# A decoder layer on one core: the first two convolution contexts prepared inside attention's last iterations

**Trace summary.** One profiled execution on the slowest core, in us unless ns is written; L12 is line 12 of the kernel. 1 busy time (PEld: TensorE's weight loads), 2 busy tenths in 40 slices (PEclk: granted clock), 3 DMA queues, 4 the chain that ended last, 5 costly groups with the idle time before them and its releaser, 6 DMA issues.

```text
span 2620.7 us, 42741 instructions
## 1 busy us (share of the span) xinstructions
PE 2506.5 (96%) x14856; PEld 2126.6 (81%) x14856; DVE 1096.2 (42%) x1977; ACT 1135.9 (43%) x2836; POOL 713.0 (27%) x675
## 2 busy tenths in 40 slices
PE   6999999999969999996999999999999999999998
PEld 5778788788849899995888888888888888888887
DVE  4555655555548898884312111221222112211221
ACT  3676766666656666664322222222222222222222
POOL 3444344343427788780000000000840000000000
PEclk8999999999989999997999999999999999999999
DMA  6575657566634555555311101110321011101100
GB/s 144 86 125 88 120 89 113 101 108 109 97 85 131 158 174 169 169 153 173 129 57 65 65 12 53 65 65 16 128 99 65 16 49 65 65 21 44 65 17 17
DMA packets 129940, 233.65 MB, mean 89 GB/s; under 512 B 12312, under 2 KB 20792, under 8 KB 129824
## 3 DMA queue, kind: packets, MB, share of 16 engines
q1 hardware_dynamic: 125104, 223.12, 35.2%
q0 software_dynamic: 2560, 8.39, 1.0%
q10 hardware_dynamic: 2160, 0.53, 0.1%
HBM read 131.18 MB, written 50.50 MB: 69 GB/s over the span
## 4 chain that ended last, share of the span: by engine, by line
PE 53%; DMA 0%; DVE 0%; ACT 0%; SPq 0%; issue 0%; DVEq 0%; ACTq 0%
PE moe_bank L744 18%; PE moe_bank L746 18%; PE moe_bank L745 18%; DMA w_stage<-in_w 0%; DVE w_lo L1373 0%; ACT L1317 0%; SPq L1240 0%; SPq L1244 0%; DVE x_rows L1404 0%; ACT w_hi L1303 0%; DVE h_lo L1387 0%; SPq L1232 0%; ACT hid L1317 0%; ACT h_hi L1321 0%; DVE tile_sum L1336 0%
## 5 line engine op out<-in xcount | busy, mean ns | idle before, releaser
L1387 DVE TENSOR_TENSOR h_lo<-hid,h_hi 128x512 fp32r<-128x512 f32 x256 | 183.1, 715 | 1075.6 <-ACT h_hi L1321 1075.6
L1317 ACT ACTIVATE hid<-moe_bank,b_cols 128x512 f32<-128x512 f32 x256 | 176.6, 690 | 1021.9 <-PE moe_bank L746 1021.9
L744 PE MATMUL moe_bank<-z_hi,w_hi 128*128 128x512 f32 x1024 | 399.1, 390 | 3.0 <-DVE w_lo L1373 3.0
L744 PE MATMUL moe_bank<-w_hi,h_hi 128*128 128x512 f32 x1024 | 398.5, 389 | 0.9 <-DVE h_lo L1387 0.9
L746 PE MATMUL moe_bank<-z_hi,w_lo 128*128 128x512 f32 x1024 | 398.8, 389 | 0.0
L745 PE MATMUL moe_bank<-z_lo,w_hi 128*128 128x512 f32 x1024 | 398.8, 389 | 0.0
L746 PE MATMUL moe_bank<-w_hi,h_lo 128*128 128x512 f32 x1024 | 398.4, 389 | 0.0
L745 PE MATMUL moe_bank<-w_lo,h_hi 128*128 128x512 f32 x1024 | 398.3, 389 | 0.0
L744 PEld LDWEIGHTS moe_bank<-z_hi,w_hi 128*128 128x128 f32 x1024 | 192.6, 188 | 43.2 <-issue 3.0
L744 PEld LDWEIGHTS moe_bank<-w_hi,h_hi 128*128 128x128 f32 x1024 | 192.2, 188 | 41.1 <-DVE h_lo L1387 1.3
L745 PEld LDWEIGHTS moe_bank<-z_lo,w_hi 128*128 128x128 f32 x1024 | 192.7, 188 | 40.0
(11 more groups left out here) (180 smaller groups left out, 4692.0 us busy)
## 6 DMA issues: line engine op xcount, KB each, us to landing
q_stack<-r_hi SPq DMA_DIRECT2D x64, 256.0 KB, 5.0
k_stack<-r_hi SPq DMA_DIRECT2D x64, 256.0 KB, 6.1
z_hi<-zT_d SPq DMA_DIRECT2D x16, 1024.0 KB, 7.6
z_lo<-zT_d SPq DMA_DIRECT2D x16, 1024.0 KB, 9.5
x_rows<-x_d SPq DMA_DIRECT2D x16, 1024.0 KB, 8.3
x_in<-in_x SPq DMA_DIRECT2D x16, 512.0 KB, 4.7
q_stack<-r_lo SPq DMA_DIRECT2D x32, 256.0 KB, 6.8
k_stack<-r_lo SPq DMA_DIRECT2D x32, 256.0 KB, 7.9
```

Of the source, the lines that this page charges most:

```text
L744: pe.matmul(out, lhs[0], rhs[0], start=first, stop=False)
L1317: act.activation(hid[:, j % 2, :], h_bank[j % 4][:], ACT.Gelu_apprx_tanh, bias=b1_cols[:, e, j:j + 1]).then_inc(h_bank_free, 1)
L1387: dve.tensor_tensor(h_lo[:, j % 2, :], hid[:, j % 2, :], h_hi[:, j % 2, :].bitcast(F32), ALU.subtract).then_inc(h_low, 1)
```

**Old kernel.**

- time, median of 3 runs: 2618.99 us (2616.6 to 2621.91)
- the profiled execution: its time, its span: 2622.41 us, 2620.7 us
- TensorE busy (PE): 2506.5 us, 96% of the span
- VectorE, ScalarE, GpSimd busy: 1096.2, 1135.9, 713.0 us
- last matmul of attention starts: at 765.46 us
- memory set by the convolution's block: from 769.03 us
- first `conv_y` matmul starts: at 787.95 us
- `yT_lo` on VectorE (L481), 64 times: shortest 483, median 485, longest 1658 ns
- the busy shares of TensorE, 770 to 780 and 780 to 790 us: 1.70 and 3.93 of 10 us
- granted TensorE clock there: 0.50 of full speed in both

**Reference program.**

```
x = x + attention(layernorm(x))           # x: 16 x 256 x 512, 16 heads of 32, causal, rotary, with Wqkv, bqkv, Wo, bo
x = x + xattn(ctx, ctx, layernorm(x))     # ctx: 16 x 256 x 512, head_dim 8, so 32 heads
x = x + ffn(layernorm(x))                 # 8 experts, 2 chosen for all tokens by summed router logits, DFF 2048

def xattn(k, v, q, ssm_kernel, D, head_dim):         # k = v = ctx
    kv = einsum('bhil,bhjl->bijhl', k_, v_)          # products of every pair of a head's 8 rows
    y = irfft(rfft(kv, 2L) * rfft(ssm_kernel, 2L))[..., :L]    # causal convolution along L = 512
    out = y + kv * D
    return einsum('bijhl,bhil->bjhl', out, q_)       # contracted with the normalised x
```

**Change tried.** The buffers that heads 0 and 1 need for their contexts are allocated ahead of attention (`Ahead`), at addresses that overlap the projection weights `wT_hi` and `wT_lo`, which are read for the last time in iteration 15. In iteration 16 the contexts of heads 0 and 1 are loaded, turned (slots 3 and 9), copied and squared by ScalarE (slots 4 and 10) and multiplied by VectorE (slots 5 and 11). ScalarE makes `kv_hi` of head 0 in slot 7 of iteration 16, GpSimd its `kv_lo` in slot 5 of iteration 17. The tap bands of head 0 and the gate's rows are loaded at the end of iteration 16's queue on SyncE. The convolution leaves these pieces out (`prepared`), and TensorE runs block column 0 of head 0 at the start of step -1 instead of at its end.

```diff
+class Ahead:
+    def __init__(self, nc, ctx):
...
+        with nc.sbuf_tensor("wT_hi", [P, KT, 3 * C], F32R) as w_hi, nc.sbuf_tensor("wT_lo", [P, KT, 3 * C], F32R) as w_lo:
+            self.wT = w_hi, w_lo
+        self.kv_hi, self.kv_lo = (sb(f"kv_{w}0", [P, KT, PAIR], F32R)[:] for w in ("hi", "lo"))
+        self.pairs = [sb(f"pairs{i}", [P, KT, PAIR])[:] for i in range(2)]
+        self.kT = sb("kT", [P, KT, KX])[:]
+        self.ctx_rows = sb("ctx_rows", [P, C])[:]
+        self.taps_hi, self.taps_lo = (sb(f"taps_{w}0", [P, C], F32R)[:] for w in ("hi", "lo"))
+        self.gate_rows = sb("gate_rows", [P, C + 2 * P])[0:CI, 0:C]
...
@@ attention
+        ahead_bank = g_bank[1]
 @block.sync
+            def load_ctx(h):
+                src = ctx_in[:, h * CI:(h + 1) * CI, :].rearrange("b i c -> i b c")
+                sp.dma_start(ahead.ctx_rows, src).then_inc(S["ctx_loaded"], 16)
             def body(b0, b1, b2, b3):
+                if b2 and not b1:
+                    sp.wait_ge(qk_done, 4 * B)
+                    sp.wait_ge(v_done, 2 * B)
+                    load_ctx(0)
                 if b3:
                     row3 = sp.snap(b3.n)
                     ge(sp, x_mid_stored, b3.n * 32)
...
                         sp.dma_start(xm[t * P:(t + 1) * P, row3, :], x_res[:, t, :]).then_inc(x_mid_stored, 16)
                 if b1:
                     stack_up(b1, 2)
+                if b2 and not b1:
+                    sp.wait_ge(taps_stored, 32)
+                    for w, dst in ((0, ahead.taps_hi), (1, ahead.taps_lo)):
...
+                        sp.dma_start(dst.bitcast(F32), band).then_inc(ahead.taps_loaded, 16)
+                    sp.dma_start(ahead.gate_rows, gate_w).then_inc(S["gate_loaded"], 16)
+                    sp.wait_ge(S["ctx_turned"], 1)
+                    load_ctx(1)
 @block.gpsimd, for s in range(12)
+                    if s == 5 and not b2 and b3 and not b1:
+                        pool.wait_ge(S["kv_hi_done"], 1)
+                        pool.tensor_tensor(ahead.kv_lo, ahead.pairs[0], ahead.kv_hi.bitcast(F32), ALU.subtract).then_inc(S["kv_lo_done"], 1)
 @block.scalar, for s in range(12)
                     if b2:
                         exps(b2, s)
+                    if b2 and not b1:
+                        if s == 4:
+                            context_out(0)
+                        if s == 7:
+                            pairs_high()
+                        if s == 10:
+                            context_out(1)
+            def context_out(h):
+                act.wait_ge(S["ctx_turned"], h + 1)
+                ge(act, S["pairs_done"], h * 2)
+                src = ahead_bank[:].rearrange("p (k t) -> p k t", k=KT)
+                act.activation(ahead.kT[:, :, 0:P], src, ACT.Copy).then_inc(S["kT_out"], 1)
+                act.activation(ahead.kT[:, :, P:KX], src[:, :, 0:64], ACT.Copy).then_inc(S["kT_out"], 1)
+                act.activation(ahead.pairs[h][:, :, PAIR_AT[0]:PAIR_AT[0] + P], src, ACT.Square).then_inc(S["squares_done"], 1)
+            def pairs_high():
...
+                act.activation(ahead.kv_hi, ahead.pairs[0], ACT.Copy).then_inc(S["kv_hi_done"], 1)
 @block.vector, for s in range(12)
+                    if b2 and not b1 and s in (5, 11):
+                        context_pairs((5, 11).index(s))
 @block.tensor
+            def turn_context(h):
+                pe.wait_ge(S["ctx_loaded"], 16 * h + 16)
+                if h == 0:
+                    pe.wait_ge(qk_out, 4 * B)
+                    pe.wait_ge(v_out, 2 * B)
+                else:
+                    pe.wait_ge(S["squares_done"], h)
+                    pe.wait_ge(S["pairs_done"], 2 * h)
+                for k in range(KT):
+                    ins = pe.transpose(ahead_bank[:, k * P:(k + 1) * P], ahead.ctx_rows[:, k * P:(k + 1) * P], ident[:])
+                ins.then_inc(S["ctx_turned"], 1)
                     general(s, b1, b3)
+                    if b2 and not b1 and s in (3, 9):
+                        turn_context((3, 9).index(s))
                     if s < 3 and b3:
                         values(b3, s + 9)
                     if s >= 3 and b2:
                         values(b2, s - 3)
@@ convolution
+def prepared(head, count):
+    return isinstance(head.n, int) and head.n < count
 @block.sync
-            sp.dma_start(gate_rows[:], gate_w).then_inc(S["gate_loaded"], 16)
...
-                if split:
+                if split and not prepared(split, 1):
...
-                    ge(sp, S["ctx_turned"], early.n)
-                    src = ctx_in[:, bass.ds(h * CI, CI), :].rearrange("b i c -> i b c")
-                    sp.dma_start(ctx_rows[:], src).then_inc(S["ctx_loaded"], 16)
+                    if not prepared(early, 2):
+                        ge(sp, S["ctx_turned"], early.n)
+                        src = ctx_in[:, bass.ds(h * CI, CI), :].rearrange("b i c -> i b c")
+                        sp.dma_start(ctx_rows[:], src).then_inc(S["ctx_loaded"], 16)
                     ge(sp, S["mid_normed"], early.n - 1)
                     sp.dma_start(mid_rows[early.parity][:], mid_v[bass.ds(h * P, P), :]).then_inc(mid_loaded[early.parity], 16)
 @block.gpsimd
-                if split:
+                if split and not prepared(split, 1):
                     pool.wait_ge(S["kv_hi_done"], split.n + 1)
 @block.scalar
-                if split:
+                if split and not prepared(split, 1):
...
-                if front:
+                if front and not prepared(front, 2):
 @block.vector
-                if front:
+                if front and not prepared(front, 2):
                     make_pairs(front)
 @block.tensor
-                if front:
+                if split and prepared(split, 1):
+                    convolve(split, 0)
+                if front and not prepared(front, 2):
...
                     turn(qT_bank, q_rows, S["mid_turned"])
-                if split:
+                if split and not prepared(split, 1):
                     convolve(split, 0)
```

More of the change, by code:

```diff
@@ L88, with sb @@
 CONST_LOADS = 3 + 3 * KT
+class Ahead:
+    def __init__(self, nc, ctx):
+        def sb(name, shape, dt=F32):
+            return ctx.enter_context(nc.sbuf_tensor(name, shape, dt))
+        with nc.sbuf_tensor("wT_hi", [P, KT, 3 * C], F32R) as w_hi, nc.sbuf_tensor("wT_lo", [P, KT, 3 * C], F32R) as w_lo:
[6 more added lines that the diff above has]
+        self.gate_rows = sb("gate_rows", [P, C + 2 * P])[0:CI, 0:C]
+        names = ("gate_loaded", "ctx_loaded", "ctx_turned", "kT_out", "squares_done", "pairs_done", "kv_hi_done", "kv_lo_done")
+        self.sems = {nm: ctx.enter_context(nc.semaphore("conv_" + nm)) for nm in names}
+        self.taps_loaded = ctx.enter_context(nc.semaphore("conv_taps_loaded0"))
 class Batch:
@@ L112, in schedule, with attention @@
         body(*batches(n))
-def attention(nc, x, Wqkv, bqkv, Wo, bo, cos_t, sin_t, ssm_kernel, ssm_D, x_mid, taps_d):
+def attention(nc, x, Wqkv, bqkv, Wo, bo, cos_t, sin_t, ssm_kernel, ssm_D, x_mid, taps_d, ctx_in, gate_w, ahead):
     with ExitStack() as ctx:
@@ L128, in attention @@
         x_res = w_stage[:, NT:2 * NT, :]
-        wT_hi, wT_lo = sb("wT_hi", [P, KT, 3 * C], F32R), sb("wT_lo", [P, KT, 3 * C], F32R)
+        wT_hi, wT_lo = ahead.wT
         woT_hi, woT_lo = sb("woT_hi", [P, KT, C], F32R), sb("woT_lo", [P, KT, C], F32R)
@@ L211, in attention @@
         xm = x_mid
+        S = ahead.sems
+        ahead_bank = g_bank[1]
         block = ctx.enter_context(nc.Block())
@@ L260, in body @@
                     stack_up(b1, 2)
+                if b2 and not b1:
+                    sp.wait_ge(taps_stored, 32)
+                    for w, dst in ((0, ahead.taps_hi), (1, ahead.taps_lo)):
+                        band = taps_d[w, 0, :]
+                        band = bass.AP(tensor=band.tensor, offset=band.offset, ap=[[1, P], [1, C]])
+                        sp.dma_start(dst.bitcast(F32), band).then_inc(ahead.taps_loaded, 16)
+                    sp.dma_start(ahead.gate_rows, gate_w).then_inc(S["gate_loaded"], 16)
+                    sp.wait_ge(S["ctx_turned"], 1)
+                    load_ctx(1)
             schedule(sp, body)
@@ L421, in body @@
                         exps(b2, s)
+                    if b2 and not b1:
[13 more added lines that the diff above has]
+            def pairs_high():
+                act.wait_ge(S["pairs_done"], 2)
+                act.wait_ge(S["squares_done"], 1)
+                act.activation(ahead.kv_hi, ahead.pairs[0], ACT.Copy).then_inc(S["kv_hi_done"], 1)
             schedule(act, body)
@@ L487, in rotated, with context_pairs @@
                                   r_hi[:, i % 2, :].bitcast(F32), ALU.subtract).then_inc(r_lo_done, 1)
+            def context_pairs(h):
+                dve.wait_ge(S["kT_out"], h * 2 + 2)
+                dve.wait_ge(S["squares_done"], h + 1)
+                k, p, bank = ahead.kT, ahead.pairs[h], ahead_bank[:]
```

(31 more changed lines are left out.)

**Outcome.** The edit cost 0.51% of the run time.

| | before | changed |
|---|---|---|
| time, median of 7 runs | 2618.53 us (2616.3 to 2621.91) | 2630.12 us (2627.59 to 2635.61) |
| ratio, 95% interval | | 1.0051 (1.0041 to 1.006) |
| profiled execution: its time, its span | 2622.41 us, 2620.7 us | 2631.67 us, 2630.0 us |
| last attention matmul starts | 765.46 us | 788.84 us |
| first block column of `conv_y` starts | 787.95 us | 793.66 us |

The change made the kernel slower, by about half a per cent. The last matmul of attention starts 23.4 us later and `q_rows` of head 0 is turned 14.2 us later, so the convolution's start gives 9.2 us back.

What follows compares the result with a forecast made beforehand. TensorE was taken to bound the kernel, but to stand still between attention's last product and the first convolution. Terms: -8 + 5.5 + 1.5 + 3.7 = +2.7 us, perhaps 0.5 more for clock; forecast 2622 us, range 2614 to 2629.

Steps and rivals of the forecast that it cites:

- 10.7 us added in attention: Attention's last iterations: 5.5 us wait for head 1's context, 1.5 us of transposes, copies and pairs, 3.7 us for the last `yT_lo`.
- The two waits that were forecast: Attention: TensorE stands about 5.5 us for head 1's context, and about 3.7 us more for the last `yT_lo`.
- the work itself: Attention: transposes, ScalarE's copies and VectorE's pairs for the contexts add about 1.5 us.
- what the convolution saves: Convolution start: `q_rows` turned near 780 instead of 787.2 us, first block column already run; 8 us off.
- the norm chain that remains: Convolution start: `mid_rows` issued 1.2 us earlier, lands 4.7 us later, then some 6 us until `q_rows` can be turned.
- a first block column that has already run: Convolution start: head 0's first block column, about 1.5 us, is done before `q_rows` is turned.
- the wait for head 1's context: Attention, iteration 16: load issued near 748, lands at 753, TensorE there at 747.6 us; it stands about 5.5 us.
- VectorE held up by `kv_lo`: Attention, last iteration: the last `yT_lo` falls into GpSimd's `kv_lo` (5.05 us), so the output projection waits about 3.7 us more.
- the first context fits into idle time: Attention, iteration 16: head 0's context was claimed to fit into idle time, with no cost in the sum.
- the clock: Attention: a longer idle TensorE may restart at the lower clock, as near 760 us, costing half a microsecond more.

**Why the prediction was wrong.**

Forecast was no change: 8 us saved at the start of the convolution against 10.7 us added in attention, 2622 us in all, with 2614 to 2629 as the range. Measured were 2630.12 us against 2618.53 (ratio 1.0051, 1.0041 to 1.006): slower by half a per cent, and above the range. The two waits that were forecast came. The loss is larger because a third came that the forecast had put at nothing, because the low clock behind the waits cost more, and because the work itself did.

**The main cause.** The contexts' loads and GpSimd's `kv_lo` were put where engines that work in order stand behind them. Three waits of TensorE, with the low clock behind them, are the loss: 4.80 us behind row 14's x rows, which landed late behind the load of the first context, 5.42 us for the second context, and 5.82 us (2.74 before) for VectorE's last `yT_lo`, which `kv_lo` held up. With all three removed and the contexts still prepared in attention (only `kv_lo` back in the convolution) the ratio fell from 1.0051 to 0.9996 (0.9987 to 1.0005), that is by 14.4 us. One at a time, with head 1's context loaded early the ratio was 1.0024 (7 us back), with `kv_lo` back in the convolution 1.0035 (4 us), and with GpSimd's bias addition put behind its spread of the inverse sums 1.0040 (3 us by the ratios, 6.6 us by the trace). The three add up to the 14 us, but the intervals of the last two overlap the changed kernel's, so that only the first and the sum are clear by the times alone.

**Right, with errors that cancel: what the convolution saves.** 8 us were forecast from the norm chain that remains (load, statistics, table load, Newton steps, scaling) and a first block column that has already run. From the start of attention's last output projection to the turning of head 0's `q_rows` it is 28.7 us before and 20.5 after: 8.2 saved. The chain behind the load took 6.05 us, as forecast (6), but the load reached VectorE 2.9 us after its issue and not 4.7. Against that, the last output projection ran 1.0 us longer, at the lower clock. The block column, counted on top, was lost again: behind it TensorE ran at the lower clock until 806.8 us, where the kernel before was back at full clock by 790.5. Counted up to the turning of head 1's `q_rows` (797.54 us before, 812.02 after) the saving is 7.9 us.

**Right in the mechanism, in its size by luck: the wait for head 1's context.** It was forecast from SyncE's order: the load stands behind a store of `x_mid`, two tap bands and the gate, is issued 0.4 us after TensorE has come to its place, and lands some 5 us later, so TensorE stands 5.5 us. The trace has 5.42 us, but two errors cancel in it. The load was issued 1.6 us ahead of TensorE (755.81 against 757.38) and not behind it, since TensorE was held up more than SyncE; and it let TensorE go on only 7.0 us after the issue. With a landing of 5 us the wait would have been 3.4 us, by an estimate from these figures. With the load issued early, at 733.42 us, the wait was gone.

**Right: VectorE held up by `kv_lo`.** One `yT_lo` of the kernel before, beside a GpSimd addition, had taken 1.66 us instead of 0.48; from that the last one was expected to be held until `kv_lo` ends, for 3.7 us. It took 4.04 us, 3.6 more than alone, and 0.48 once `kv_lo` was elsewhere. TensorE's wait for it was 2.74 us before, 5.82 with the change, and 2.25 with `kv_lo` elsewhere. VectorE's `pairs` (1.76 us with or without GpSimd beside it) take one input from PSUM and were not held up; `yT_lo` reads two tensors from SBUF. The Trainium skill, "SBUF — State Buffer", section "SBUF: two separate sides", states just this distinction: a VectorE instruction with two SBUF inputs contends with a GpSimd instruction that reads SBUF, and whoever comes second stands for the whole instruction. The trace agrees.

**Wrong: "the first context fits into idle time".** This is the step that failed. The term was put at nothing, without a reason, and nothing was said of the queue into which the load goes. The 256 KB were issued 0.8 us ahead of row 14's x rows, while the DMA engines were at a share near 1 (1.05 to 1.12 from 722 to 734 us). The x rows landed 6 us later (GpSimd began its addition at 737.44 instead of 731.23), although in the kernel before GpSimd already stood 4.5 us for that load. Behind the addition stands the spread of the inverse sums, and TensorE waited 4.80 us for that, besides 1.3 us for the context itself. The last output projection starts 23.4 us later than before, where the forecast had 10.7 us of cost and half a microsecond of clock. Of the 12 us by which this exceeds the forecast, these two waits are 6.1, and 2.2 more are the slower matmuls behind the second one. With the load cut to 32 KB the addition began at 731.18, both waits were gone, and the ratio fell to 1.0014. The Trainium skill, "DMA: Bandwidth & Descriptors", section "Two DMAs through the same engine are not ordered", says that descriptors within one queue of a DMA engine start in order. The trace agrees in so far as the x rows, issued second, were late only with the whole first load ahead of them: it was 14.1 us from their issue to GpSimd's addition, against 7.8 in the kernel before and 7.3 with the small load.

**Wrong in size: the clock.** Half a microsecond was set down for a TensorE that restarts at the lower clock. The lower clock came behind each of the three waits. From 740 to 750 us the mean granted clock was 0.72, from 760 to 770 us 0.53, and in the stretch at the lower level of 1.2 GHz the four context transposes took 1.12 us, where they took 0.66 at full clock. The first output projection alone lost 2.2 us (5.1 instead of 2.9), and the last one 1.0 (7.94 from its first matmul to its last, instead of 6.95). Between the place behind head 1's transposes and the last product with the values, another 3.0 us were lost, to the clock and to ScalarE's and VectorE's work on head 1 together.

**Wrong in size: the work itself.** 1.5 us were set down for transposes, copies and pairs. ScalarE's `kv_hi` of head 0 (2.12 us) was in no term; behind it TensorE waits 1.72 us for ScalarE, in a place where it did not wait before. With the three waits gone, attention's last output projection still started 8.0 us later than before, through waits of 6.95 us for the first context (1.27), the k rows (1.54), ScalarE (3.01) and VectorE (1.13), and about 1 us of transposes. This is about what the convolution saves, and so even that kernel gained nothing.

**What came back by itself.** Of the 14.5 us between the two traces at head 5 of the convolution, about 5 were gone by head 9, since the kernel before has two heads of 14.8 and 14.5 us there (12.5 in the changed kernel), in both of its profiles, behind a DMA issue of 2.0 us on SyncE. That is most of why the spans differ by 9.3 us only. The changed kernel with the first context's load cut to 32 KB has such an issue too, of 2.07 us, at another head, so it need not belong to the kernel before. Without the profiler the medians differ by 11.6 us; whether the long issue is there too, is open.

**What to carry to other kernels.**

Before work is moved into an earlier stage to fill its idle time, look at the queue that its load enters and at every engine that waits for the loads behind it: here 256 KB ahead of one load made TensorE stand 6.1 us, where nothing had been set down. On engines that work in order, put the wait for a load as late as its consumer allows. Issue the load early, but ask which load behind it is waited for sooner: head 1's context gained from an earlier place, and head 0's did harm in an early one. Add to each stall of TensorE the matmuls at the lower clock behind it, here 2.2 us on a stall of 4.8. And when a size comes out right, check its parts, since two errors can cancel in it.

**What was new about the hardware.**

- Behind a TensorE wait of 4.8 us the twelve 128x512 matmuls of a projection took 5.1 us instead of 2.9; behind one of 5.4 us, which ended at 762.80, the mean granted clock from 760 to 770 us was 0.53. In the kernel before, matmuls resumed at 758.51 behind a wait of 2.74 us, and the mean granted clock from 759.5 to 762.9 us was 0.51.
- A VectorE instruction of 0.48 us with two SBUF inputs took 4.04 us beside a GpSimd one of 5.24 us that had started 1.5 us ahead; one that reads PSUM and SBUF (0.42 us) was not longer in the same stretch.
- A 256 KB load issued on SyncE let its consumer go on 5.0 us after the issue with only the small gate load issued just ahead of it (769.44 to 774.43 us in the kernel before), 7.0 us behind two tap bands and the gate (755.81 to 762.80), and 9.3 us with the DMA engines at a share of 1.05 to 1.12 (722.54 to 731.88).
- A single DMA issue on SyncE took 2.03 and 2.11 us at the same instruction in two executions (the median of the 32 is 0.36). Late tap bands and a clock of 0.66 follow it, and the two heads there took 4.3 us more than in the changed kernel. That the issue is the cause is read from the order of the rows; no run shows it.
